# Two softmax attentions: a third PSUM bank for the scores of the maxima, and the outputs' transposes one head earlier

### What does this kernel compute?

```python
# layer "at0" (L0_attn): rotary self-attention, 16 heads of 8
q = _apply_rope(xq, cos, sin)
k = _apply_rope(xk, cos, sin)
scores = jnp.einsum('bqhd,bkhd->bhqk', q, k) / jnp.sqrt(HEAD_DIM)
attn = jax.nn.softmax(scores, axis=-1)
out = jnp.einsum('bhqk,bkhd->bqhd', attn, xv)
...
# layer "xa1" (L1_xattn): attention to the context, causal, masked rows
scores = jnp.einsum('bhqd,bhkd->bhqk', q, k) / SQRT_DK
scores = jnp.where(m != 0, NEG, scores)
attn = jax.nn.softmax(scores, axis=-1)
ctx = jnp.einsum('bhqk,bhkd->bqhd', attn, v).reshape(b, s, d)
return ctx @ WO
```

### Which lines change?

From the second batch on the scores for the maxima rotate over banks 0, 1 and 5, and the wait on `_red` lets TensorE be one head further ahead. The transposed maxima of these batches go to bank 7 in place of 5, so waits are added between them and the token rows and the projection, which use bank 7 too. The token rows and the outputs move from slots 11 and 12 to slots 10 and 11.

```diff
+        def max_bank(b, h):
+
+            return h % 2 if b == 0 else (0, 1, 5)[(H * (b - 1) + h) % 3]
+
+        def turned_bank(b):
+
+            return 7 if b else 5
...
-                                    ps[:, k % 2, at:at + n].rearrange("p (c q) -> p c q", q=P),
+                                    ps[:, max_bank(b, k), at:at + n].rearrange("p (c q) -> p c q", q=P),
...
-                                            ps[:, k % 2, :].rearrange("p (t k) -> p t k", t=TPB), AX.X, ALU.max,
+                                            ps[:, max_bank(b, k), :].rearrange("p (t k) -> p t k", t=TPB), AX.X, ALU.max,
...
-                        v.tensor_tensor(qk[:, g, 0, :], qk[:, g, 0, :].bitcast(f32), ps[:, 5, 0:T],
+                        v.tensor_tensor(qk[:, g, 0, :], qk[:, g, 0, :].bitcast(f32),
+                                        ps[:, turned_bank(bb), 0:T],
                                         ALU.subtract if causal else ALU.add).then_inc(s(L + "_mrg"), 1)
-                    if k in (11, 12) and p >= 0:
-
-                        t = k - 11
+                    if k in (10, 11) and p >= 0:
+
+                        t = k - 10
                         outputs(p, t)
...
-                    pe.wait_ge(s(L + "_red"), H * b + h + 1)
+                    if H * b + h < H + 3:
+                        pe.wait_ge(s(L + "_red"), H * b + h + 1)
+                    else:
+                        pe.wait_ge(s(L + "_red"), H * b + h)
+                    if (b, h) == (1, 2):
+                        pe.wait_ge(s(L + "_mrg"), 1 + G)
...
-                        last = pe.matmul(ps[:, h % 2, at:at + seen], qk[:, g, 0, t * P:t * P + P], km[:, h, 0:seen],
+                        last = pe.matmul(ps[:, max_bank(b, h), at:at + seen], qk[:, g, 0, t * P:t * P + P], km[:, h, 0:seen],
...
                     pe.wait_ge(s(L + "_mrg"), G * b + g + 1)
+                    if (b, g) == (1, 0):
+                        if causal:
+                            pe.wait_ge(s("xa1_lo"), 3)
+                        else:
+                            pe.wait_ge(s("ctx_ev"), NT)
+                            pe.wait_ge(s("at0_vev"), 2)
+                    if b >= 1 and g == 2:
+                        pe.wait_ge(s(L + "_on"), 1 + TPB * b)
+                    if causal and b >= 1 and g == 3:
+                        pe.wait_ge(s(L + "_res"), TPB + TPB * b)
                     for t in range(TPB):
-                        last = pe.transpose(ps[:, 5, t * P:t * P + P], nmax[:, place(t), g, :], ident[:, :])
+                        last = pe.transpose(ps[:, turned_bank(b), t * P:t * P + P], nmax[:, place(t), g, :], ident[:, :])
...
                 def token_rows(b, t):
                     if t == 0:
                         pe.wait_ge(s(L + "_oT"), 1 + 2 * b + 2)
+                        pe.wait_ge(s(L + "_mrg"), 1 + G * B if b == B - 1 else 1 + G * (b + 1) + 2)
...
                     if k == 14:
                         pe.wait_ge(s(L + "_on"), 1 + TPB * b + TPB)
+                        if b < B - 1:
+                            pe.wait_ge(s(L + "_mrg"), 1 + G * (b + 1) + 3)
...
-                    if k in (11, 12) and b >= 1:
-                        token_rows(b - 1, k - 11)
+                    if k in (10, 11) and b >= 1:
+                        token_rows(b - 1, k - 10)
```

### What does the profiler show before the change?

One profiled execution on the slowest core, in us unless ns is written; L12 is line 12 of the kernel. 1 busy time (PEld: TensorE's weight loads), 2 busy tenths in 40 slices (PEclk: granted clock), 3 DMA queues, 4 the chain that ended last, 5 costly groups with the idle time before them and its releaser, 6 DMA issues.

```text
span 463.8 us, 8248 instructions
## 1 busy us (share of the span) xinstructions
PE 425.1 (92%) x2634; PEld 334.4 (72%) x2634; DVE 344.5 (74%) x987; ACT 301.6 (65%) x592; POOL 144.8 (31%) x227
## 2 busy tenths in 40 slices
PE   7999899999996975898988978999999999999997
PEld 6677777768744964677866646888788888888885
DVE  6656867888679877678687777686868686868665
ACT  1777587643284623366654676878787878787882
POOL 5572300414183103365546311313121212121220
PEclk9999999999998987699999999999999999999999
DMA  7513552000220000011110020202020202020201
GB/s 264 136 42 110 157 154 68 19 1 2 80 102 1 1 1 0 23 33 33 31 28 21 0 93 0 93 0 91 2 91 1 92 0 92 0 91 2 91 7 40
DMA packets 15334, 24.30 MB, mean 52 GB/s; under 512 B 5184, under 2 KB 11968, under 8 KB 13888
## 3 DMA queue, kind: packets, MB, share of 16 engines
q1 hardware_dynamic: 14864, 22.97, 15.5%
q10 hardware_dynamic: 432, 0.85, 0.5%
HBM read 19.55 MB, written 0.59 MB: 43 GB/s over the span
## 4 chain that ended last, share of the span: by engine, by line
PE 45%; DVE 6%; issue 3%; ACT 2%; POOL 1%; POOLq 0%; DVEq 0%
PE ps L1832 6%; PE ps L1869 6%; PE ps L1868 6%; PE ps L1867 6%; PE ps L1834 6%; PE ps L1833 6%; DVE masked L964 2%; PE ps L1489 2%; PE ps L1446 2%; PE ps L1815 1%; PE ps L1456 1%; DVE odif L999 1%; ACT bigr L813 1%; PE ps L1501 1%; ACT ps L814 1%
## 5 line engine op out<-in xcount | busy, mean ns | idle before, releaser
L1244 DVE TENSOR_TENSOR bigr<-ps,bigr 128x512 fp32r<-128x512 f32 x128 | 86.1, 688 | 44.3 <-ACT ps L814 43.4
L813 ACT ACTIVATE bigr<-ps,b 128x512 fp32r<-128x512 f32 x128 | 90.0, 703 | 30.9 <-PE ps L1834 30.9
L672 ACT ACTIVATE big<-ps 128x512 f32<-128x512 f32 (+1 forms) x128 | 69.1, 549 | 46.8 <-PE ps L1456 45.1
L814 ACT ACTIVATE ps<-ps,b 128x512 f32<-128x512 f32 x128 | 86.9, 679 | 0.0
L546 POOL TENSOR_TENSOR xnT<-xnT,big 128x512 f32<-128x512 f32 x30 | 38.9, 1298 | 137.6 <-DVE big L1252 137.6
L1446 PE MATMUL ps<-bigr,qk 128*128 128x256 f32 (+1 forms) x256 | 63.0, 332 | 6.2 <-DVE nmax L971 2.6
L971 DVE TENSOR_REDUCE nmax<-ps 128x2 f32<-128x512 f32 x64 | 42.8, 689 | 19.2 <-PE ps L1446 18.7
L1446 PEld LDWEIGHTS ps<-bigr,qk 128*128 128x128 f32 x256 | 40.7, 197 | 20.5 <-issue 10.9
L1832 PE MATMUL ps<-k1hi,w1hi 128*128 128x512 f32 x128 | 52.1, 407 | 2.3 <-DVE bigr L1244 2.3
L964 DVE CUSTOM_DVE_ANT_0 masked<-ps,later 128x128 f32<-128x128 f32 (+1 forms) x128 | 39.2, 352 | 16.2 <-PE ps L1446 15.7
L1834 PE MATMUL ps<-k1lo,w1hi 128*128 128x512 f32 x128 | 50.7, 396 | 0.0
(11 more groups left out here) (222 smaller groups left out, 783.1 us busy)
## 6 DMA issues: line engine op xcount, KB each, us to landing
big<-gates SPq DMA_DIRECT2D x8, 1024.0 KB, 4.5
bigr<-qk SPq DMA_DIRECT2D x112, 32.0 KB, 1.9
wi<-in_wi SPq DMA_DIRECT2D x4, 512.0 KB, 4.3
wo<-in_wo SPq DMA_DIRECT2D x4, 512.0 KB, 4.6
big<-in_sel SPq DMA_DIRECT2D x1, 1024.0 KB, 6.3
wo<-in_w SPq DMA_DIRECT2D x1, 1024.0 KB, 4.9
wi<-in_w SPq DMA_DIRECT2D x1, 1024.0 KB, 7.0
x<-in_x SPq DMA_DIRECT2D x2, 256.0 KB, 3.2
```

The costliest lines, as they stand in the source:

```text
L672: act.activation(prob[:, h % 8, c], ps[:, 2 + h % 2, c], ACT.Exp, scale=DH ** -0.5).then_inc(s(L + "_exp"), 1)
L813: act.activation(ghi[:, u % 2, c, :], ps[:, c, :], ACT.Gelu_apprx_tanh, bias=b1[:, u % E1, c:c + 1])
L814: act.activation(ps[:, c, :], ps[:, c, :], ACT.Gelu_apprx_tanh, bias=b1[:, u % E1, c:c + 1]).then_inc(s("ff1_gel"), 1)
L1244: v.tensor_tensor(glo[:, u % 2, c, :], ps[:, c, :], ghi[:, u % 2, c, :].bitcast(f32), ALU.subtract).then_inc(s("ff1_glo"), 1)
```

### What were the times without the change?

| | us |
|---|---|
| median of 3 runs | 466.13 (465.44 to 466.77) |
| the profiled execution | 465.51 |
| its span in the profile | 463.8 |
| TensorE busy (matmuls) | 425.1 (92%) |
| VectorE busy | 344.5 (74%) |
| ScalarE busy | 301.6 (65%) |
| GpSimd busy | 144.8 (31%) |

### What was predicted before the run?

Both attentions were taken as close to TensorE's own work, so at most its idle time could come back. 1.2 + 1.2 + 1.0 - 0.8 - 0.6 - 0.4 = 1.6 us less gave 464.5 us, range 461.8 to 467.3 us.

### What happened to the run time?

Slower: a run takes 2.0% more time than it did.

The changed kernel takes 474.12 us (median of 4, 473.32 to 475.26) where the kernel before takes 465.97 us (median of 4): a ratio of 1.0202, 95% interval 1.0158 to 1.0247, and 8.2 us slower by the medians. Timed again later it was 474.28 us beside 465.26 us, 1.0180 (1.0123 to 1.0237).

A forecast was written before the change was run, and what follows sets the result against it.

The forecast's parts named there:

- The earlier slots: Token rows and outputs one head earlier: 1.0 us back for output transposes, 0.8 and 0.6 us added at token rows.
- the second token rows would wait: Without value products ahead, their wait for VectorE's chain grows 0.1 to 0.3 us a batch, 0.6 us over three.
- the first token rows would wait: Following merge and ScalarE's oT copy by one head adds 0.1, perhaps 0.3 us a batch; 0.8 us in all.
- the transposes of the normalised outputs would win 1 us: Outputs a head earlier give these transposes two heads of time instead of one: 1 of 1.6 us back.
- The waits for a maximum would shrink: Score pairs wait for the maximum three heads back, not two: 1.2 us back in each attention, of 4.6 us waits.
- One wait for the last merge out of the old bank: A single added wait for the last merge out of the old bank, about 0.4 us.
- The way to the other side: Bank 7 alternates maxima and outputs; TensorE waits for VectorE, about 0.7 us more in each of six batches: about 468.5 us.

### Why was the prediction wrong?

The prediction was 464.5 us, and the measured time is 474.12 us.

**The main cause.** The token rows and outputs were moved one head earlier. That move alone made the kernel before 13.1 us slower (476.89 against 463.82 us, a ratio of 1.0271). With the move undone and the rest of the change kept, 5.3 us of loss were left (469.15 against 463.82 us, 1.0086), so the banks have a smaller loss of their own. The change costs 1.6 us in the first attention, 5.8 us in the second and 3.0 us behind it. In the first attention the two token rows share one bank, with VectorE's division of the first between them. The value products (0.86 us) used to fill that gap and now come behind it. With them put back ahead of the second token rows the first attention took 84.32 us, where it had taken 86.18 us (84.54 us before the change). Behind the last batch both outputs now stand ahead of the first GELU remainder in VectorE's program, and the next expert product waits 1.99 us for it. With the remainder put back between the outputs that stretch went from 19.8 to 16.8 us, its value before the change. In the second attention TensorE's wait for the second token rows grows from 1.7 to 4.7 us in three batches. There about 2 of the 5.8 us go with TensorE's granted clock, which falls to half (1.2 of 2.4 GHz), and the rest stays whatever fills that wait. With both orders restored and everything else of the change kept, the kernel took 468.39 us beside 465.30 us, 0.5% over the kernel before in place of 2%. Each of the two repairs alone gained 2.2 and 1.1 us by the medians, which is within the noise; only both together are clear of it.

**Step by step.**

- *The earlier slots: 1.0 us back for the transposes of the normalised outputs, 0.8 and 0.6 us paid for the token rows, so 0.4 us lost.* This is the step that failed. Alone the slots cost 13.1 us. The sum added up single waits of TensorE in full batches of the second attention, but TensorE and VectorE wait for each other there, and a full batch became 1.3 us longer with the slots alone, at whole clock (18.32 to 19.58 us).
- *Within it, the second token rows would wait 0.1 to 0.3 us a batch more, 0.6 us in all.* In the three batches of the second attention the wait went from 1.7 to 4.7 us, 1.0 us a batch. The prediction named the value products that left the gap, but priced only a part of their 0.86 us, although VectorE's chain between the two takes 1.8 us (232.67 to 234.48 us in the trace before). For the first attention it had no term. There the wait grew from 0.2 to 1.3 us, and the value products put back ahead brought the stage back to 84.32 us. In the second attention they did not bring time back at whole clock: 20.45 us for a full batch of the changed kernel, 20.47 us with them ahead.
- *Within it, the first token rows would wait 0.1 to 0.3 us more a batch for the copy oT, 0.8 us in all.* They waited 1.4 us in four batches, 1.0 us of it in three batches of the first attention. The mechanism was right, the size too small. Not counted was that VectorE then stands still for them as well, 0.38 us in one batch of the second attention.
- *Within it, the transposes of the normalised outputs would win 1 us.* Their 1.6 us of waits for the outputs fell to 0.6 us, now for a merge. The step held as a count of waits and brought no time that a stage shows.
- *The waits for a maximum would shrink, by 2.4 of 4.6 us.* They did, and by more: from 2.6 to 0.2 us in the first attention and from 2.0 to 0.2 us in the second. But the time did not follow. With the banks alone the first attention became 0.5 us shorter, and the second 3.2 us longer. The step took a wait removed for time won; in the second attention TensorE waited at other instructions for the same engine.
- *One wait for the last merge out of the old bank, 0.4 us.* It came once, in the second attention, with 0.7 us (at 207.04 us), and the first full batch there is longer by as much.
- *The way to the other side: bank 7's hand-overs, about 0.7 us in each of six batches (468.5 us).* The hand-over is real. With the outputs in their old slots the transposed maxima waited for them 3.9 us in three batches of the second attention and 0.9 us in the first, and that kernel took 469.15 us, 5.3 us over the kernel before on the same chip. In the change itself the earlier slots take that wait away (0.6 us are left, in front of the projection's transposes). So it costs, but it does not make the loss of the change.
- *Nothing was said of the end of the second attention.* The sum went through full batches only. The slot that moved also holds an instruction of the next layer in the last pass, and there lay 3.0 us.
- *Nothing was said of the clock.* Before, the granted clock was whole from 194.3 us to the end. After, it was at half for 3.4 us from 238.3 us, 3.4 us from 258.8 us and 6.8 us from 279.2 us. TensorE had stood still for 1.58 us ahead of each of the first two (until the second token rows at 237.81 and 258.44 us), and for 1.39 and 1.99 us ahead of the third. With the waits in the batches filled with products that nobody reads the clock stayed whole there, and the second attention took 89.93 us in its profile instead of 92.08 and 92.67 us. The median time (472.56 us beside 463.82 us, ratio 1.0207) did not confirm that gain, so about 2 us for the clock in the batches is what the traces show, and not more.

The page "TensorE: Matmul & The Clock Gate" of the Trainium skill, Part 1, says that TensorE's clock is gated between 1.2 and 2.4 GHz by how busy the engine has been of late, and that activity releases it. By that rule filling the wait should keep the clock, and the trace agrees: 1.00 over the 65 us of the batches. It was 1.00 in the batches without any filling, too, where only the slots were moved.

**What of the rest.** In the second attention some 3.2 to 4.2 us remain in every variant, whatever was put right (86.29 us before; 89.53 with the banks alone, 89.70 with the slots alone, 89.93 with the wait filled, 90.08 and 90.47 with the value products ahead). The losses do not add. In each trace with the earlier slots VectorE waits 2.8 us more for TensorE than before: 2.3 us or more for the projection's products against 0.8 us, and 1.7 us or more for the token rows against 0.4 us. TensorE in turn waits for VectorE's outputs or for maxima behind them. The reading that this exchange around the outputs and the projection is the common limit fits all of them; no kernel tested it, by a shorter chain of VectorE or otherwise, and the cause of this part stays open.

### What carries over to other kernels?

Where two steps on one engine need the other engine between them, look at what fills the gap before moving them: moving both steps earlier without their filler turns hidden work into a wait, even when each wait elsewhere becomes shorter. Do not expect the filler alone to bring the time back where the two engines wait for each other: it did in the first attention and did not in the second. Count waits removed as time won only if the next wait on the same engine is not for the same producer. When a slot of a software pipeline moves, walk through the last pass as well as a full one, since it holds work of the next layer whose place relative to the moved slot changes too.

### What did the runs show of the hardware?

The falls of TensorE's clock stood at nearly the same places in three profiles with the changed kernel's batches (238.3 and 258.8 us, 238.6 and 259.1 us, 239.1 and 259.5 us), and single waits of no more than 1.6 us stood before them. The wait alone does not decide it: behind the same wait of 1.58 us in the first full batch the clock fell in one of these profiles (at 218.1 us) and not in the other two, and with two banks for the maxima it did not fall in any of the batches. A fall of 3.4 us made that batch about 1 us longer (21.50 against 20.45 us), in the same kernel. The kernel before varies with the clock as well: among its executions one with a mean granted clock of 0.978 took 462.43 us and one with 0.960 took 468.60 us, 1.3% apart without any change, so a difference of half a per cent between two variants here is not clear of it.
